# Ternary weights made in the attentions' ends, attention constants made in the feed-forward part, first pair's features first

**Trace summary.** One profiled execution on the slowest core, in us unless ns is written; L12 is line 12 of the kernel. 1 busy time (PEld: TensorE's weight loads), 2 busy tenths in 40 slices (PEclk: granted clock), 3 DMA queues, 4 the chain that ended last, 5 costly groups with the idle time before them and its releaser, 6 DMA issues.

```text
span 4313.9 us, 122446 instructions
## 1 busy us (share of the span) xinstructions
PE 3749.4 (87%) x50750; PEld 2088.2 (48%) x50750; DVE 3097.8 (72%) x5187; ACT 2551.9 (59%) x3768; POOL 1241.4 (29%) x1082
## 2 busy tenths in 40 slices
PE   3789999999999999967779999999986598989997
PEld 1365556555555555535545555555553233333333
DVE  7688889888989888835523766766773677777772
ACT  5356666666766666643233555655653276767775
POOL 0366556666656566510000000000000011111120
PEclk7899999999999999975568999999998699999998
DMA  0222222223222222200110000000000301000000
GB/s 18 71 63 75 74 68 77 71 63 83 72 73 70 66 78 74 67 21 16 24 30 3 4 4 4 4 3 4 4 1 24 108 19 21 20 20 20 20 2 15
DMA packets 85389, 167.55 MB, mean 39 GB/s; under 512 B 23336, under 2 KB 37208, under 8 KB 83568
## 3 DMA queue, kind: packets, MB, share of 16 engines
q1 hardware_dynamic: 84816, 159.40, 14.2%
HBM read 40.87 MB, written 8.52 MB: 11 GB/s over the span
## 4 chain that ended last, share of the span: by engine, by line
PE 39%; issue 22%; POOL 18%; DVE 12%; ACT 6%; DMA 1%; SPq 1%; POOLq 0%; DVEq 0%; ACTq 0%
POOL arena L990 9%; POOL arena L994 7%; PE banks L1305 6%; PE banks L2263 5%; PE banks L1268 3%; ACT arena L2399 2%; PE banks L1286 2%; DVE arena L1462 2%; PE banks L2221 2%; PE banks L2237 2%; PE banks L1324 1%; POOL arena L974 1%; DVE arena L1481 1%; DVE arena L2476 1%; ACT arena L1397 1%
## 5 line engine op out<-in xcount | busy, mean ns | idle before, releaser
L2476 DVE TENSOR_REDUCE arena<-banks 128x2 f32<-128x1024 f32 x512 | 614.4, 1223 | 216.5 <-PE banks L2228 108.8
L2399 ACT ACTIVATE arena<-banks 128x1024 f32<-128x1024 f32 x512 | 521.0, 1024 | 224.1 <-PE banks L2244 104.5
L990 POOL TENSOR_TENSOR arena<-arena 128x512 f32<-128x512 f32 x384 | 424.6, 1126 | 624.0 <-DVE arena L873 616.5
L994 POOL TENSOR_TENSOR arena<-arena 128x1024 f32<-128x1024 f32 x192 | 532.8, 2775 | 15.1
L1462 DVE CUSTOM_DVE_ANT_0 arena<-arena,banks 128x512 f32<-128x512 f32 (+3 forms) x640 | 361.8, 603 | 142.7 <-issue 137.6
L522 PE MATMUL banks<-arena 128*128 128x512 f32 x768 | 369.6, 626 | 30.3 <-issue 14.1
L1405 ACT ACTIVATE arena<-banks 128x512 f32<-128x512 f32 (+3 forms) x320 | 168.7, 527 | 336.9 <-PE banks L1287 335.8
L2263 PE MATMUL banks<-arena 128*32 128x256 f32 x4096 | 334.2, 393 | 21.1 <-issue 15.7
L1397 ACT ACTIVATE arena<-arena 128x128 f32<-128x128 f32 (+15 forms) x256 | 328.7, 1285 | 15.3 <-DVE arena L1474 9.9
L1268 PE MATMUL banks<-arena 64*128 64x512 f32 (+3 forms) x1280 | 318.9, 574 | 7.7 <-issue 5.6
L1542 POOL COPY arena<-arena 128x512 f32<-128x512 f32 x32 | 19.7, 615 | 1052.4 <-DVE arena L1488 1052.4
(11 more groups left out here) (436 smaller groups left out, 7764.1 us busy)
## 6 DMA issues: line engine op xcount, KB each, us to landing
arena<-arena SPq DMA_DIRECT2D x768, 64.0 KB, 2.0
arena<-arena SPq DMA_DIRECT2D x96, 384.0 KB, 3.6
arena<-arena SPq DMA_DIRECT2D x96, 128.0 KB, 3.4
arena<-in_lf_wqkv SPq DMA_DIRECT2D x6, 1024.0 KB, 5.2
arena<-features_k SPq DMA_DIRECT2D x32, 128.0 KB
arena<-arena SPq DMA_DIRECT2D x8, 512.0 KB
arena<-features_q SPq DMA_DIRECT2D x16, 216.0 KB
arena<-in_lf_wqkv SPq DMA_DIRECT2D x6, 512.0 KB, 4.3
```

The costliest lines, as they stand in the source:

```text
L990: nc.gpsimd.tensor_tensor(r[:, :, e * H2:(e + 1) * H2], q[:, j, :, (1 - e) * H2:(2 - e) * H2], s[:, j, 1, e * H2:(e + 1) * H2].unsqueeze(1 ...
L994: nc.gpsimd.tensor_tensor(a, a, lf_rb, ALU.add).then_inc(S("lf_rot" + x), 1)
L2399: nc.scalar.activation(bi_PT[n % 4], PS[:, 2 * bi_slot("S", n):2 * bi_slot("S", n) + 2].rearrange("p a b -> p (a b)"), ACT.Exp).then_inc(S ...
L2476: nc.vector.tensor_reduce(bi_max[j % 2][:, t, :, c], PS[:, 2 * slot:2 * slot + 2], AX.X, ALU.max).then_inc(S("bi_mx"), 1)
```

**Old kernel.**

- median of three runs: 4309.13 us
- the profiled execution's own time: 4315.73 us
- its span: 4313.9 us
- PE busy / DVE / ACT / POOL: 3749.4 / 3097.8 / 2551.9 / 1241.4 us
- chain that ended last: PE 39%, issue 22%, POOL 18%, DVE 12%, ACT 6%, DMA 1%, SPq 1%
- 3240 to 3270 us: PE busy, granted clock: 24.22 of 30 us, 0.89
- 3270 to 3300 us: 16.87 of 30 us, 0.66
- 3330 to 3360 us: 19.21 of 30 us, 0.77; DMA 187 GB/s
- 3360 to 3400 us: 4.05 of 40 us, 0.62; DMA 163 GB/s
- POOL copy of 128x512 f32 (L1542), mean: 615 ns
- POOL subtraction or addition of 128x512 f32 (L990), mean: 1126 ns
- DVE cast of 128x2048 to bf16 (L2451), subtraction (L2454), mean: 1226, 2293 ns
- PE, two later groups of the first product (L1073), 3302.23 and 3309.11 us: x8 in 3.43 us each

**Task.**

```python
xn = _layernorm(x)
x = x + _L2_attn_ref(xn, ...) + _L2_ffn_ref(xn, ...)      # 16 heads of 64, causal; then:
#   _bitlinear(w): scale = clip(mean(|w|, axis=1)); tern = clip(round(w / scale), -1, 1)
#   h = x @ (tern_fc * scale).T + gate * (x @ v.T @ fast_b.T @ u.T)
#   out = relu(h)**2 @ (tern_proj * scale).T
xn = _layernorm(x)
x = x + _L3_attn_ref(xn, ...) + _L3_ffn_ref(xn, ...)      # 16 heads of 8; then:
#   logits = q @ k.T / sqrt(8) - softplus(decay_alpha) * |i - j|, softmax over all keys
#   h = gelu(x @ tern(W1).T + b1); out = h @ tern(W2).T + b2, tern(w) by one mean of |w|
```

**Modification.** It is made of four pieces.

1. Layer 2's feed-forward weights are loaded when 28 of the attention's 32 parts of output are done, and made and turned in the last steps (16 and 17) of the attention. Layer 3's are loaded, made and turned in the last rounds of that attention, in the same way.
2. The last attention's constants (slopes, row of distances, identity and masks in bf16) are loaded and made during layer 2's feed-forward part. The row is cut in three on GpSimd (`bi_early_pool`) in place of VectorE (`cut(2, bi_row)`), and its features are written in that part.
3. q and k stand with the head outside the channel, so that a pair of heads is a slice of partitions. The first pair's features are written and loaded before the rest, one of its two heads by ScalarE's queue.
4. TensorE and ScalarE don't wait for all of layer 3's norm; TensorE waits for it chunk by chunk.

```diff
+        def tf_fast_pe(pe, j):
+
+            if j == 0:
+                pe.wait_ge(S("tf2_w_in"), 96)
+                nc.tensor.matmul(PS[0:16, 0, 0:P], tf_fb[0:16], tf_v[0:16], start=True, stop=True).then_inc(S("tf2_fv"), 1)
+            else:
+                pe.wait_ge(S("tf2_fv_kept"), 1)
+                for m in range(HT):
+                    t = nc.tensor.matmul(PS[:, 1, m * P:(m + 1) * P], tf_uT[0:16, m], tf_fv[0:16], start=True, stop=True)
+                t.then_inc(S("tf2_uv"), 1)
+
+        def tf_mean_pe(pe):
+            pe.wait_ge(S("tf3_sums"), 2)
+            nc.tensor.matmul(PS[:, 0, 0:HT + 1], avg, tf_sum, start=True, stop=True).then_inc(S("tf3_mean"), 1)
+
+        def tf_turn_pe(pe, L):
+            n = f"tf{L}_"
+            for j, (s, bank) in enumerate(((tf_tern[:, 0], 2), (tf_tern[:, 1], 3))):
+                pe.wait_ge(S(n + "tern"), j + 1)
+                for m in range(HT):
+                    t = nc.tensor.transpose(PS[:, bank, m * P:(m + 1) * P], ck(s, m, P), ident)
+                t.then_inc(S(n + "turned"), 1)
+
...
+        def tf_abs_act(act, L):
+            n = f"tf{L}_"
+            act.wait_ge(S(n + "w_in"), 96 if L == 2 else 48)
+            nc.scalar.activation(tf_abs[:, 0], tf_in.rearrange("p a b -> p (a b)"), ACT.Abs).then_inc(S(n + "abs"), 1)
+            nc.scalar.activation(tf_abs[:, 1], tf_out, ACT.Abs).then_inc(S(n + "abs"), 1)
+
+        def tf_fast_act(act):
+            act.wait_ge(S("tf2_fv"), 1)
+            nc.scalar.activation(tf_fv[0:16], PS[0:16, 0, 0:P], ACT.Copy).then_inc(S("tf2_fv_kept"), 1)
+            act.wait_ge(S("tf2_uv"), 1)
+            nc.scalar.activation(tf_uv.rearrange("p a b -> p (a b)"), PS[:, 1], ACT.Copy, scale=tf_gate).then_inc(S("tf2_uv_kept"), 1)
+
+        def tf_turned_act(act, L):
+            for j, t in enumerate((tf_inT, tf_outT)):
+                act.wait_ge(S(f"tf{L}_turned"), j + 1)
+                nc.scalar.activation(t.rearrange("p a b -> p (a b)"), PS[:, 2 + j], ACT.Copy).then_inc(S(f"tf{L}_wT"), 1)
+
...
+                    if aside and c == 1:
+                        aside(act)
...
+            sp.wait_ge(S("at_o"), 28)
+            tf_early_sp(2)(sp)
 
         def at_pe(pe):
...
                             sums(l, q, end)
+                    if end and c == 16:
+                        if s == 0:
+                            pe.wait_ge(S("at_logit"), 640)
+                            tf_fast_pe(pe, 0)
+                        if s == 1:
+                            tf_fast_pe(pe, 1)
+                        if s == 3:
+                            tf_turn_pe(pe, 2)
                     if c % 2 and q >= 0 and s == 0:
                         out_(l, q, end)
                     if at_makes(c, end) and s >= 2:
...
                         turned(l, 5 * c + s - 1)
+                    if end and c == 16 and s == 0:
+                        tf_abs_act(act, 2)
+                        tf_fast_act(act)
                     if c % 2 == 0 and q >= 0 and s == 3:
                         inverse(l, q)
+                    if end and c == 16 and s == 3:
+                        tf_turned_act(act, 2)
                     if at_makes(c, end) and s >= 2:
                         made(l, c, s - 2)
...
                             rsum(l, q)
+                            if end and c == 16:
+                                tf_early_dve(dve, 2)
                         if s == 4:
                             normalise(l, q)
                     if c % 2 and q >= 0 and s == 1:
...
+        def bi_early_sp(sp):
+            for n, t in (("alpha", bi_alpha), ("row", bi_row), ("off", bi_offs), ("tri", bi_tri), ("wqk", bi_wqk), ("bqk", bi_bqk), ("wv", bi_wv), ("woT", bi_woT), ("bv", bi_bv)):
                 sp.dma_start(t, d["at3_" + n]).then_inc(S("bi_const_in"), 16)
-
-            def feature(dst, src):
-                sp.dma_start(dst, src).then_inc(S("bi_feat_in"), 16)
-
-            for j, p in enumerate(bi_QP):
-                sp.wait_ge(S("bi_parts"), p + 1)
-                o = 8 * j + (6 if j >= 4 else 0)
-                feature(bi_fq[o:o + bi_D].rearrange("e h t -> (e h) t"), bi_part[p])
-            for j, p in enumerate(bi_KP):
-                sp.wait_ge(S("bi_parts"), p + 4)
-                feature(bi_fk[8 * j:8 * j + bi_D].rearrange("e h t -> (e h) t"), bi_part[3 + p])
             for m in range(3):
-                sp.wait_ge(S("bi_parts"), m + 7)
+                sp.wait_ge(S("bi_jparts"), m + 1)
                 t = bi_part[6 + m]
                 for s in range(2):
-                    feature(bi_fj[s, m], t[32 * s:32 * s + 32])
-                    feature(bi_fq[32 + 3 * s + m], t[64 + 16 * s:80 + 16 * s])
+                    bi_feature(sp, bi_fj[s, m], t[32 * s:32 * s + 32])
+                    bi_feature(sp, bi_fq[32 + 3 * s + m], t[64 + 16 * s:80 + 16 * s])
                 if m == 0:
                     sp.wait_ge(S("bi_zeroed"), 1)
                     for p in range(2):
                         for o in (0, 64):
-                            feature(bi_q[p][o + 54:o + 60], t[96:102])
-                            feature(bi_kl[p][o + 32:o + 38], t[102:108])
-                            feature(bi_kr[p][o + 32:o + 38], t[108:114])
+                            bi_feature(sp, bi_q[p][o + 54:o + 60], t[96:102])
+                            bi_feature(sp, bi_kl[p][o + 32:o + 38], t[102:108])
+                            bi_feature(sp, bi_kr[p][o + 32:o + 38], t[108:114])
+
+        def bi_load_q(eng, k, p, x):
+            h, o = bass.ds(k * 2 + x, 1), 64 * x
+            eng.dma_start(bi_q[p][o:o + 54], bi_fq[:, h].rearrange("r o t -> (r o) t")).then_inc(S(f"bi_head_in{p}"), 16)
+
+        def bi_load_k(eng, k, p, x):
+            h, o = bass.ds(k * 2 + x, 1), 64 * x
+            for s, t in enumerate((bi_kl[p], bi_kr[p])):
+                for to, part in ((slice(o, o + 32), bi_fk[0:32, h]), (slice(o + 38, o + 54), bi_fk[32:48, h])):
+                    eng.dma_start(t[to], part.rearrange("r o t -> (r o) t")).then_inc(S(f"bi_head_in{p}"), 16)
+
+        def bi_load_j(eng, k, p, x):
+            h, o = bass.ds(k * 2 + x, 1), 64 * x
+            for s, t in enumerate((bi_kl[p], bi_kr[p])):
+                eng.dma_start(t[o + 54:o + 60], bi_fj[s].rearrange("m (r h) t -> (m r) h t", r=2)[:, h].rearrange("r o t -> (r o) t")).then_inc(S(f"bi_head_in{p}"), 16)
+
+        def bi_load_v(eng, k, p):
+            eng.dma_start(bi_v[p], bi_va[:, bass.ds(k * 2, 2)]).then_inc(S(f"bi_head_in{p}"), 16)
+
+        def bi_load_wo(eng, k, p):
+            eng.dma_start(bi_wo[p], d["at3_wo"][bass.ds(k, 1)].rearrange("o p f -> (o p) f")).then_inc(S(f"bi_head_in{p}"), 16)
+
+        def bi_sp(sp):
+            sp.wait_ge(S("bi_feat_in"), 16 * 24)
+            for p in range(2):
+                bi_load_wo(sp, p, p)
+                for x in range(2):
+                    bi_load_j(sp, p, p, x)
+            first, rest = slice(0, 2), slice(2, bi_H)
+
+            def q_part(j, h, sem):
+                sp.wait_ge(S("bi_parts"), bi_QP[j] + 1)
+                o = 8 * j + (6 if j >= 4 else 0)
+                sp.dma_start(bi_fq[o:o + bi_D, h].rearrange("e h t -> h e t"), bi_part[bi_QP[j]][bi_D * h.start:bi_D * h.stop]).then_inc(S(sem), 16)
+
+            def k_part(j, h, sem):
+                sp.wait_ge(S("bi_parts"), bi_KP[j] + 4)
+                sp.dma_start(bi_fk[8 * j:8 * j + bi_D, h].rearrange("e h t -> h e t"), bi_part[3 + bi_KP[j]][bi_D * h.start:bi_D * h.stop]).then_inc(S(sem), 16)
+
+            for j in range(6):
+                q_part(j, first, "bi_feat_in")
+            for j in (0, 3, 5, 1, 4, 2):
+                k_part(j, first, "bi_feat_in")
             sp.wait_ge(S("bi_feat_in"), 16 * 36)
+            sp.sem_inc(S("bi_written"), 1)
+            bi_load_q(sp, 0, 0, 0)
+            bi_load_k(sp, 0, 0, 0)
             sp.wait_ge(S("bi_va"), NB)
             sp.wait_ge(S("bi_ones"), 1)
+            bi_load_v(sp, 0, 0)
+            for j in range(6):
+                q_part(j, rest, "bi_rest_in")
+                k_part(j, rest, "bi_rest_in")
+            bi_load_v(sp, 1, 1)
+            sp.wait_ge(S("bi_rest_in"), 16 * 12)
 
             def load(k, p):
-                def part(dst, src):
-                    sp.dma_start(dst, src).then_inc(S(f"bi_head_in{p}"), 16)
-
                 for x in range(2):
-                    h, o = bass.ds(k * 2 + x, 1), 64 * x
-                    part(bi_q[p][o:o + 54], bi_fq[:, h].rearrange("r o t -> (r o) t"))
-                    for s, t in enumerate((bi_kl[p], bi_kr[p])):
-                        part(t[o:o + 32], bi_fk[0:32, h].rearrange("r o t -> (r o) t"))
-                        part(t[o + 38:o + 54], bi_fk[32:48, h].rearrange("r o t -> (r o) t"))
-                        part(t[o + 54:o + 60], bi_fj[s].rearrange("m (r h) t -> (m r) h t", r=2)[:, h].rearrange("r o t -> (r o) t"))
-                part(bi_v[p], bi_va[:, bass.ds(k * 2, 2)])
```

(100 more changed lines are left out.)

40 lines of the change are left out of this document (9 added, 31 removed).

**After the run.** Run time went down by 1.2%.

| | before | after |
|---|---|---|
| median | 4308.42 us (4 runs, 4305.94 to 4310.85) | 4256.64 us (4 runs, 4249.99 to 4261.55) |
| ratio | | 0.9879, 95% interval 0.9861 to 0.9897 |
| profiled execution, its span | 4315.73, 4313.9 us | 4260.98, 4259.2 us |
| PE / DVE / ACT / POOL busy | 3749.4 / 3097.8 / 2551.9 / 1241.4 us | 3743.3 / 3102.1 / 2551.6 / 1256.9 us |

A forecast was written before the change was run, and what follows sets the result against it. The prediction took three stretches with TensorE idle (16, 13.6 and 69 us) as the bound. Its terms, -13 - 12 - 36 + 5 = -56 us from the kernel before, gave 4253 us, range 4241 to 4270.

The forecast's parts named there:

- Second layer's weights made in the attention's end: Before the second feed-forward part: nearly all of 16 us of loads and ternary weights goes, attention ends 3.3 us later; net -13.
- The last layer's: Before the last product: nearly all of 13.6 us of loads and weights goes, last attention ends about 2 us later; net -12.
- From the last norm to the first logits: Last attention's start: q right at the norm, only the first pair's features written and read first; 33 us for 69, -36.
- The other reasons: Last attention's start: q starts right at the norm (-13 us), the cut of the row (2.5 us) leaves, two cuts stay (17 us).
- A tail of 5 us in the feed-forward part: Feed-forward part: GpSimd's row cut, some 16 us from about 16 us into 29 us of products, then SyncE's last issues; +5 us.
- The clock: First products of both feed-forward parts: 9.6 and 9.3 us for 16 instructions may shrink by a microsecond each.
- The way to a slower kernel: First pair's reads wait as before, GpSimd cuts several times longer, weights delay attentions by what they saved: 4320 us; slower 0.02.

The follow-up runs named there:

- four small steps at the tail and the loads: Against the changed kernel, besides squares on ScalarE: slopes ahead of VectorE's addition, small products sooner, v apart, eight row feature issues at the last attention's start; 4249.91 us, 0.9854.

**Why the prediction was right, and where its reasons were not.**

I forecast 4253 us (4241 to 4270); 4256.64 was measured, ratio 0.9879 (0.9861 to 0.9897). The main cause is the one forecast: three stretches in which TensorE waited for set-up, 16.1, 69.3 and 13.6 us long, were shortened to 0.8, 34.0 and 0.2 us. That is 64 us, of which 3.0 were given back in the second attention's end and 6.6 in the feed-forward part behind it; with -0.3 from the remaining stretches the two profiles are 54.7 us apart. Each of the three came back when its cause alone was undone: 13 to 17 us, 28 us in its stretch, and 12 to 15 us.

- **Second layer's weights made in the attention's end, forecast -13 us.** Right. The gap went from 16.1 to 0.8 us, and the attention ended 3.0 us later (3.3 forecast). With these weights made late again alone, the kernel took 0.9918 of before, 13 to 17 us more than the changed kernel. Why the attention ends later is less sure: VectorE's weights do wait for TensorE's product of u and v, but with that product moved forward this end took 15.6 us, where it takes 15.9 to 18.4 us in kernels without the move and 13.0 before.
- **The last layer's, forecast -12 us.** Right. A gap of 13.4 us went, and 1.3 to 1.8 us came back in the attention's last stretch. Made late again alone: 0.9914 of before, 12 to 15 us more.
- **From the last norm to the first logits, forecast 69 to 33 us, measured 34.0 us.** The size was right, and one of its reasons failed. I wrote that 33 us from the last cut to the first logits would become 12 because only the first pair's features go first; it became 14.1 of 34.1. With all heads' features written first again, all else as changed, the stretch was 36.1 us: the order is worth 1.5 to 2 us. The chains show what went instead. Before, SyncE issued the row's 24 transfers behind the last cut it waited for, for 16 us from 3367.27 on, and the last one took 2.0 us to land; the features of q and k had gone out beside the cuts, from 3348.84 on. Now the row's transfers go out in the feed-forward part, and behind the last cut stand 3.25 us until the last feature has landed: 15 us less. Another 4 us are load issues that no longer stand in front of the last load, half of them because ScalarE's queue takes one head (with one queue the stretch was 1.7 to 2.3 us longer). The other reasons stand: 9 us of loads and 4 of slopes were ahead of q, and q now leaves PSUM 0.4 us behind the norm. With constants and row at the start of the last attention again, all else as changed, the stretch was 62.1 us, 28 us more. But the 9 us of loads did not need the earlier stage: in that run they went beside the norm, since SyncE no longer waits for the norm's end.
- **A tail of 5 us in the feed-forward part, from GpSimd's row cut and SyncE's issues.** This step failed in its mechanism, and its term was too small. The part takes 28.6 us with constants and row out of it and 37.7 to 39.4 us with them, so the cost is 9 us or more (against before, 31.1 us, it looks like 6.6, because the part also starts at a higher clock now). The tail itself was well judged: SyncE's last issue ended 33.0 us behind the first product, 4.4 us past the 28.6. What the forecast left out is that VectorE's squares are held up by GpSimd: a square of 512 columns takes 2.37 us beside a GpSimd cast and 4.55 beside a subtraction, in place of 0.69. TensorE stands idle for them for 6.0 us, and its clock falls behind the idle time (granted clock 0.57 over the next 6 us, eight products in 6.24 us in place of 3.44). With GpSimd filling and not reading, four squares took 2.48 us; with the squares on ScalarE the part took 32.3 us, and SyncE's last issue ended it.
- **The clock.** One microsecond each was forecast for products that start warm. For the first product it was 2.5: its 16 instructions took 7.13 us in eleven of twelve profiles of kernels with the early weights and 8.76 in the other, in place of 9.63 (granted clock 1.00 and 0.86 over the first 14 us, 0.81 before). For the last product it was nothing that can be told from the spread: 8.68 to 9.79 us in twelve profiles of kernels with its weights early, in place of 9.30. Ahead of it TensorE was busy for 6.4 of 13 us in the changed kernel, so it doesn't start warm there.
- **The way to a slower kernel** did not come near. Its part about GpSimd's cuts was the one with something in it: beside VectorE's cuts of q and k, with the constants and the row cut at the start of the last attention again, both engines held each other up, and the cuts of q and k took 25.5 us in place of 16.9.

That the sum came within 4 us of the measurement is in part luck. Put as the forecast put its terms, the profiles give -14.8 us for the second layer's weights (with the first product's clock), -13.7 for the last layer's, -35.3 up to the first logits and +9.1 for the feed-forward part: 3.5 us more gain than forecast with the weights and 4 us more cost in the part nearly cancel.

The misjudged mechanism would have cost the next step: shortening GpSimd's tail alone, as the forecast suggests, was without gain as long as the squares were held. Cutting GpSimd's work in eighths freed the squares (784 ns on average) and lengthened the tail (21.9 us of GpSimd in place of 15.5); the kernel took 4268.56 us, against 4262.75 for the changed kernel beside it. Moving the squares to ScalarE, together with four small steps at the tail and the loads, gave 4249.91 us, 0.9854 of before.

What stays open: why executions of the same kernel differ by 5 to 18 us. Up to 10.7 us of it arise ahead of the changed stretches, and part of it goes with the granted clock (0.69 and 0.83 in the same 8 us of two executions); its cause was not looked for. Not undone alone were the waits for the norm chunk by chunk, and the row's cut on GpSimd with the constants left early, so what each of these is worth is not shown.

**What to carry to other kernels.**

Set-up that stands behind a barrier, waiting only for DRAM or for constants, belongs in the stage before it, in an engine's idle time: here this took 64 us out of 99 us of gaps and gave back 10. But look first at which instructions the idle engine will run, and beside which: GpSimd idle and VectorE half idle does not mean that both can work at once. When two transfers or two mechanisms both fit a gap, undo one alone; the order of the pairs looked like 20 us and was 2.

**What the runs showed of the hardware that was not expected.**

- A VectorE product of two SBUF tiles waited for the whole GpSimd instruction beside it where that read SBUF: 2.37 us beside a cast of 2048 columns, 4.55 beside a subtraction, 0.69 alone, and four in 2.48 us beside fills. One square got through between any two GpSimd instructions. GpSimd pays as well: casts took 2249 ns beside squares and 1889 without, subtractions 4392 and 4068.
- A VectorE copy of 16 columns took 5.25 us beside a GpSimd fill of 6144 columns (5.23 us), and 0.18 us without: for this form a fill is enough.
- Small GpSimd instructions cost more than their columns say: without squares beside them a cast of 2048 columns took 1.89 us, eight of 256 columns 2.82; a subtraction 4.07, eight 5.06.
- Writes of 6 MB in front of a load cost 1.5 to 2 us more than writes of 0.8 MB; from 3330 to 3340 us, while the cuts were being made, they moved at 333 to 371 GB/s.
- TensorE's wait of 4.25 us for squares was followed by 6 us at a granted clock of 0.57: the eight products behind it took 6.24 us in place of 3.44, so that the wait cost two thirds of its length once more.
